# Holding the first gathers of an edge stage to six blocks ahead of VectorE

## The diff under test

In the groups that do not wait for a slot, the gathers of block b (b = 6 to 15 of a layer) wait until VectorE has done the product of block b - 6.

```diff
 CHAIN = 6
+LEAD = 6
...
                     for i in range(n):
...
                         if begin and layer == 0 and par == 1 and i == 0:
                             pool.wait_ge(S["pass_over"], 1)
                             pool.wait_ge(S["pens_in"], G * 16)
+                        if begin and par * G + i >= LEAD:
+                            pool.wait_ge(S["q_used"], layer * NB + par * G + i - LEAD + 1)
                         if not begin:
                             hold(pool, S["agg"], (k - 2) * G + (layer * NB + i + 1), S["pool_passed"])
                         for j in range(QD):
                             gps.indirect_dma_start(...).then_inc(gath[par * G + i], 16)
```

## The computation

```python
for l in range(L):
    xn = _layernorm(h, ln1_g[l], ln1_b[l])
    q = (xn @ wq[l] + bq[l]).reshape(n, H, DH)
    k = (xn @ wk[l] + bk[l]).reshape(n, H, DH)
    v = (xn @ wv[l] + bv[l]).reshape(n, H, DH)
    scores = jnp.einsum('ehd,ehd->eh', q[dst], k[src]) * scale
    m = jax.ops.segment_max(scores, dst, num_segments=n)
    ex = jnp.exp(scores - m[dst])
    z = jax.ops.segment_sum(ex, dst, num_segments=n)
    attn = ex / z[dst]
    agg = jax.ops.segment_sum(attn[:, :, None] * v[src], dst, num_segments=n)
    ...
    xn2 = _layernorm(h, ln2_g[l], ln2_b[l])
    ffn = jax.nn.gelu(xn2 @ w1[l] + b1[l], approximate=False) @ w2[l] + b2[l]
    h = h + ffn
```

## The kernel as it stood

| What | Value |
|---|---|
| time before, median of 3 runs | 3874.39 us (3865.78 to 3884.16) |
| the profiled execution: time, span | 3841.41 us, 3839.6 us |
| VectorE busy | 2484.9 us (65%) |
| TensorE matmul busy | 2269.0 us (59%) |
| GpSimd busy | 1842.5 us (48%) |
| ScalarE busy | 1328.0 us (35%) |
| software DMA queue (the gathers) | 471.38 MB, 42.2% of 16 engines' span |
| gathers (L746) | 1760, 954 ns mean; idle before them 994.9 us |

### Profiler output for the unedited kernel

How to read it: one execution, slowest core, us unless ns; L and a number is a source line. 1 busy time by engine, 2 the same in 40 slices (tenths; PEclk the granted TensorE clock), 3 DMA queues, 4 the chain that set the end, 5 groups by cost and what they waited for, 6 DMA issues and landing times. The chain is left out here.

```text
span 3839.6 us, 37354 instructions
## 1 busy us (share of the span) xinstructions
PE 2269.0 (59%) x7207; PEld 1535.9 (40%) x7208; DVE 2484.9 (65%) x3957; ACT 1328.0 (35%) x3895; POOL 1842.5 (48%) x1938
## 2 busy tenths in 40 slices
PE   5634555555455555588854555555555555487898
PEld 3412333333333333365632333333333333365676
DVE  5766776777677787534435877776777777644333
ACT  1213443444344344222213444443444444222131
POOL 4055666666666666111036666666666666111000
PEclk8866666666676676699976766666766766689899
DMA  3365777777767766321246777776776767322101
GB/s 102 113 177 164 210 210 206 210 208 206 209 205 210 212 203 202 95 69 60 76 132 191 211 210 210 211 209 202 212 208 200 213 196 211 97 61 61 47 31 34
DMA packets 293455, 623.31 MB, mean 162 GB/s; under 512 B 52005, under 2 KB 163805, under 8 KB 293284
## 3 DMA queue, kind: packets, MB, share of 16 engines
q0 software_dynamic: 149904, 471.38, 42.2%
q1 hardware_dynamic: 143380, 150.27, 12.3%
HBM read 526.62 MB, written 94.78 MB: 162 GB/s over the span
## 5 line engine op out<-in xcount | busy, mean ns | idle before, releaser
L746 POOL DMA_INDIRECT ring<-kv_table,stage_ix x1760 | 1679.9, 954 | 994.9 <-issue 542.6
L992 PE MATMUL bank<-qs,hot_q 128*128 x1760 | 722.6, 559 | 678.6 <-issue 350.6
L1005 PE MATMUL bank<-ring,hot_w 128*128 128x272 f32 x1760 | 694.0, 533 | 489.4 <-issue 289.0
L1902 DVE TENSOR_TENSOR ring<-ring,bank 128x1024 f32<-128x1024 f32 x440 | 532.3, 1210 | 571.9 <-issue 362.2
L992 PEld LDWEIGHTS bank<-qs,hot_q 128*128 128x128 f32 x1760 | 466.2, 277 | 859.6 <-issue 761.0
L1005 PEld LDWEIGHTS bank<-ring,hot_w 128*128 128x128 f32 x1760 | 414.4, 255 | 754.5 <-issue 497.9
L1907 DVE TENSOR_REDUCE s<-ring 128x32 f32<-128x1024 f32 x440 | 532.5, 1210 | 4.2
L1245 ACT ACTIVATE stage_o<-bank 128x272 f32<-128x272 f32 x440 | 167.6, 386 | 515.7 <-remote 299.5
L1230 ACT ACTIVATE s<-bank 128x8 f32<-128x8 f32 x440 | 78.0, 177 | 720.2 <-remote 398.7
L1220 ACT ACTIVATE hot_q<-pos_b,row_of 128x128 f32<-128x128 bf16 x880 | 303.8, 394 | 11.7 <-DMA pos_b<-rel_d 8.7
L1919 DVE TENSOR_TENSOR bank<-ring,bank 128x512 f32<-128x512 f32 x440 | 300.5, 683 | 0.0
(11 more groups left out here) (317 smaller groups left out, 2151.0 us busy)
## 6 DMA issues: line engine op xcount, KB each, us to landing
agg_d<-stage_o SPq DMA_DIRECT2D x440, 136.0 KB
ring<-kv_table,stage_ix POOLq DMA_INDIRECT x1760
pos_b<-rel_d SPq DMA_DIRECT2D x54, 256.0 KB
kv_table<-ring SPq DMA_DIRECT2D x50, 250.0 KB
h_dram<-ring SPq DMA_DIRECT2D x15, 625.0 KB
ring<-h_dram SPq DMA_DIRECT2D x15, 625.0 KB
ring<-in_x_dram SPq DMA_DIRECT2D x10, 625.0 KB
ring<-kv_table SPq DMA_DIRECT2D x10, 625.0 KB
```

What stands on the lines that cost most here:

```text
L746: gps.indirect_dma_start(out=chunk[:, par * G + i, j, :], out_offset=None, in_=table, in_offset=bass.IndirectOffsetOnAxis(ap=stage_ix[:, p ...
L992: mm = ten.matmul(q_bank(third, i)[:, 0:QC], hot_q[:, i % 4, a * P:(a + 1) * P], qs[:, bass.ds(t * QC + a * QC, QC)], start=(a == 0), stop ...
L1005: mm = ten.matmul(b_acc[i % 2][:, lo - OWN:MC], hot_w[:, i % 4, :], chunk[:, s, j, lo:ROW], start=(j == 0), stop=(j == QD // 2 - 1), skip_ ...
L1902: tt(k_, k_, q, ALU.mult).then_inc(S["q_used"], 1)
```

## Measured

The kernel needs nearly the same time, 0.31% less.

Over twenty runs of each, the kernel after takes 3862.89 us (median, 3853.64 to 3875.73) and the kernel before 3874.18 us (3865.08 to 3888.10): 11.3 us less, a ratio of 0.9969 with a 95% interval of 0.9960 to 0.9979.

The account below looks back on a forecast made before the run. It took VectorE's products to set block 16's start at 333.92 in layer 0, the change acting only at each stage's head. The sum was -8 to +1 us; -5 taken gave 3869 us, range 3853 to 3885.

Parts of the forecast that it names:

- the sum's own bounds: Whole kernel: the head of layer 0 and a layer 1 left unchanged together give between -8 and +1 us.
- The delayed gathers have slack: Layer 0 head: GpSimd stands still 23.82 us after block 15's last gather, until the first slot is free at 333.92.
- ScalarE's long gaps may come with the stream of gathers: Layer 0, copies of blocks 5 and 6: if the 9.87 us idle gaps come with the stream, a thinner one shortens them.
- About 8 us sooner if the gaps shrink: Layer 0 head, first case: group 0 ends some 8 us sooner and block 16's gathers with it, estimated from the gaps.
- the two cases: Layer 0 head: ScalarE's gaps shorten, some 8 us sooner, or they stay, block 16 about 1 us late.
- the other case: Layer 0 head: gaps stay, blocks 13 to 15 are issued from about 317 to 335, block 16 starts about 1 us late.
- Block 10 goes out 5.4 us late: Layer 0, GpSimd: block 10 waits for block 4's product, until 285.78; block 12 for block 6's, which ends at 308.18.
- In layer 1 the wait is already met: Layer 1: block 8's product ends at 2046.16, and block 14's first gather starts only at 2048.00.
- After block 16 the ring's own wait rules again: Both layers, behind the head: from block 16 on gathers wait for free slots as before, unchanged.
- The way to a slower end: Gaps stay, late blocks 13 to 15 run into slot waits, both layers carry some 8 us: 3882 us; slower: chance 0.06.

## Looking back

### Why the prediction was right, and what it missed

The main cause of the measured 11.3 us: in the head of layer 0 of the kernel before, TensorE's query results of blocks 3 to 7 reached ScalarE and VectorE 10.1 to 18.7 us after the ends that the trace shows, while GpSimd issued gathers without a break or had just stopped, and the wait put a break of about 5 us into that stream at the right moment. With a single wait ahead of block 11's gathers, a pause of 6.74 us, the products of blocks 5 to 7 started 2.4 us apart instead of 11.2 and 9.1, block 16's gathers went out 14.4 us sooner (60.1 us after block 0's product against 74.5 us in the trace before, on the same chip), and the kernel took 16.4 us less (3825.01 against 3841.40 us). With the waits of the change on blocks 6 to 15 the same stretch was 11.7 us shorter (a mean of 64.7 us in two traces, 76.4 us in three without), and the time fell by 11.3 us.

- The forecast of 3869 us, no measurable change: the measured 3862.89 us lies inside the range of 3853 to 3885 us, but the change could be measured (0.9960 to 0.9979), and 11.3 us lie outside the sum's own bounds of -8 to +1 us. That the range held owes something to its width.
- The delayed gathers have slack: right. Before, GpSimd stood still for 23.82 us ahead of block 16; after, block 16's gathers followed block 15's at once and still started sooner.
- ScalarE's long gaps may come with the stream of gathers, and a thinner stream would shorten them: right, and shown. When the gathers were stopped after block 7, the products of blocks 4 to 7 came 2.4 us apart, the first of them 4.7 us after the stop. The prediction put the start of block 16 down to VectorE and left open what the gaps are. They are TensorE's, and VectorE only passes them on: ScalarE's copy of block 4 waits for a query that the trace shows ended 18.2 us earlier.
- About 8 us sooner if the gaps shrink, and -5 us taken between the two cases: this is the term that was mis-sized. The head became 11.7 us shorter, and the other case, in which the gaps stay and block 16 starts 1 us late, did not come about in any run. The 8 us, an estimate, allowed for shorter gaps under a thinner stream; instead a full pause removed them for two blocks.
- Block 10 goes out 5.4 us late, block 12 after block 6's product, and so on: wrong in detail. Block 10 was held for 0.24 us more than the usual 0.30 and block 12 not at all; the pauses fell ahead of blocks 11 and 14. Block 4's product came at 280.44 instead of 284.56 us, before GpSimd had paused at all, so that this shift is not the change's doing, and where the first pause fell was in part luck.
- In layer 1 the wait is already met: this step failed. It was read with 1.8 us to spare from one trace, in which VectorE's first scan was held 20.3 us. In the trace after, that scan was held 28.84 us and GpSimd paused 8.62 us ahead of block 14; with the wait in layer 1 alone it paused 3.04 us there. It cost and gave nothing that can be measured: with the wait in layer 1 alone the ratio was 0.9989 (0.9976 to 1.0002), and the way from block 0's product to block 16's gathers was 82.0 us with it, 81.1 and 82.0 us without.
- After block 16 the ring's own wait rules again, so that a start gained is kept: right for this change (11.7 us at block 16, 12.2 us at block 24's product, 11.3 us in the time). For one long stop after block 7 in place of the waits it stays open: block 16 came 9.9 us sooner, the unbroken stream behind the stop held TensorE again (block 14's product waited 16.85 us), and the time was 6.0 us lower, not told apart from no change (0.9987, 0.9971 to 1.0003).
- The way to a slower end, late blocks 13 to 15 running into the slot waits, did not come: block 15's last gather was issued at 320.3 instead of 309.2 us, and block 16's first followed it without a wait, 12.4 us earlier than before (321.56 against 333.92).

What is not shown: by what path GpSimd's issue holds TensorE's results, what starts and ends a hold within a stream, whether the matmuls or only their signals are late, and why the change in layer 0 alone gained 21 us on one chip (ratio 0.9950, 0.9933 to 0.9967), more than the 12.3 us of its head.

### What to carry to other kernels

Where one engine streams a long unbroken run of indirect gathers, look at when the other engines' results arrive, not at when the profile shows the matmul: a consumer that starts 10 to 19 us behind the shown end, released by "issue" or "remote", was the sign here. A break of a few microseconds in that stream, where the stream has slack, can be worth more than the gathers' lead: one wait did as much here (0.9955, 0.9941 to 0.9970) as ten in each layer (0.9969, 0.9960 to 0.9979), each on its own chip, and a longer stop placed earlier cannot be told from no change (0.9987, 0.9971 to 1.0003). A wait on the consumer's progress needs no place chosen by hand: in layer 0 of the trace after it held ahead of blocks 11 and 14, where the products were late, and hardly elsewhere.

### What the runs showed of the hardware

- While GpSimd issued indirect gathers back to back, one per 1.25 us, TensorE's queries of four matmuls, shown as 1.2 to 2.1 us, gave their results 9.1 to 11.2 us apart (copies of blocks 3 to 7 before); once the gathers were stopped after block 7 they came 1.4 to 2.2 us apart. TensorE's granted clock was 0.50 in most of these stretches, the lower of its two levels (1.2 GHz), but also 0.50 where the results came 2.2 and 1.6 us apart (272 to 276 us with the stop), so the clock does not account for it. The stream alone does not bring the hold about: the results of blocks 0 to 2 came 1.8 and 2.4 us apart in the same unbroken stream.
- The hold did not follow the bytes: with rows of 256 bytes in place of 2 KB, at 29 GB/s in place of 206, the scan behind TensorE's transposition still waited 22.92 us (one trace).
- The Trainium skill, in "SBUF — State Buffer", section "Who interferes with whom", says: "PE and ACT never wait on anyone." It says so of SBUF's ports, and no run here shows a port. What these runs do show is that TensorE's results can come late while GpSimd issues gathers, by whatever path: with the change, the first scan of a layer waited 9.35 and 28.84 us for a transposition.
